# Attention stage of a graph network: one-hots and weighing one step ahead, a wave's chain over three steps, three banks of sums

## The edit

Two more tables go with the chunks: the place of the bank a chunk adds into, of the bank to clear next, and of the bank that is copied out stand in memory as offsets. There are three banks of sums instead of two, and TensorE clears the next one, with a matmul of a row of zeros in bf16, ahead of each sum; ACT only copies. The banks of queries go from four to three. DVE makes the one-hot of the next step and weighs the values of the next step, and the chain of a wave stands in three steps in place of two, with a lag of 9. TensorE takes the queries first in a step, in two halves, then the transposes, then the four sums.

```diff
+SUMS = 3
...
-        self.all = st.sb("chunks", [1, 2 * CHUNKS + 1], I32)
-        self.bin, self.bank = self.all[:, 0:CHUNKS], self.all[:, CHUNKS:2 * CHUNKS + 1]
+        self.all = st.sb("chunks", [1, 4 * CHUNKS], I32)
+        by_group = self.all[:, :].rearrange("p (g n c) -> p g n c", n=4, c=GS)
+        self.bank, self.next, self.bin, self.ended = (by_group[:, :, n, :] for n in range(4))
+
+    def sums(self, g):
+        return self.all[0:1, 4 * GS * g:4 * GS * g + 2 * GS]
+
+    def tiles(self, g):
+        return self.all[0:1, 4 * GS * g + 2 * GS:4 * GS * g + 3 * GS]
+
+    def kept(self, g):
+        return self.all[0:1, 4 * GS * g + 3 * GS:4 * GS * g + 4 * GS]
...
+                nc.vector.tensor_scalar(to.bank, of_group(turn_of, 0), float(8 - SUMS), 512.0, ALU.add, ALU.mult)
...
+                nc.vector.tensor_scalar(to.next, of_group(other, 0), float(9 - SUMS), 512.0, ALU.add, ALU.mult)
...
+                last = nc.vector.tensor_scalar(to.ended, of_group(other, 1), float(7 - SUMS), 512.0, ALU.add, ALU.mult)
+                last.then_inc(numbered, 1)
...
-LAG = 8
+LAG = 9
 RING = 16
-HOTS = 10
+HOTS = 11
 MSGS = 2
 VALS = 3
-BEHIND = 5
+BEHIND = 6
...
-        zeros = st.sb("zeros", [P, W])
+        nought = st.sb("nought", [1, P + W], BF)
...
+        def queries(c, hh):
+            return K.ps[1 + (2 * c + hh) % 3]
...
+                def place(i):
+                    if i >= HOTS:
+                        dve.wait_ge(summed, GS * (i - HOTS + 1))
+                    one_hot(nc, edges, K, hot[:, i % HOTS, :, :], i).then_inc(onehot, 1)
+
+                def multiply(c):
+                    j = c % (RING // GS)
+                    dve.wait_ge(queried, c + 1)
+                    dve.wait_ge(gathered[j], 16 * GS * (c // (RING // GS) + 1))
+                    if c >= 2:
+                        dve.wait_ge(scored, c - 1)
+                    for hh in range(2):
+                        V.tensor_tensor(
+                            prod[:, c % 2, hh * 2 * D:(hh + 1) * 2 * D].rearrange("p (c d) -> p c d", d=D),
+                            queries(c, hh)[:, 0:2 * D].rearrange("p (c d) -> p c d", d=D),
+                            rows[:, GS * j + 2 * hh:GS * j + 2 * hh + 2, 0:D], ALU.mult).then_inc(product if hh else halved, 1)
...
-                def rescale(v):
-                    k = v * B
-                    b = dve.value_load(BANK[0:1, k:k + 1], min_val=0, max_val=1)
+                def rescale(v, start):
                     dve.wait_ge(read, v)
-                    dve.wait_ge(summed, k)
-                    dve.wait_ge(zeroed, k - 1)
-                    bank = K.banks[:, bass.ds(b * 512 + 6 * 512, W)].rearrange("p (h d) -> p h d", d=DH + 1)
+                    dve.wait_ge(summed, v * B)
+                    bank = K.banks[:, bass.ds(start, W)].rearrange("p (h d) -> p h d", d=DH + 1)
...
-                V.memset(K.banks[:, 6 * 512:8 * 512], 0.0)
+                V.memset(K.banks[:, (8 - SUMS) * 512:8 * 512], 0.0).then_inc(cleared, 1)
+                place(0)
                 V.memset(acc[:, :], 0.0).then_inc(cleared, 1)
-                dve.wait_ge(cleared, 1)
                 for i in range(S + LAG):
-                    last, done = full(i - 1), full(i - 2)
-                    if i < S:
-                        if i >= 2:
-                            dve.wait_ge(turned, i - 1)
-                        if i >= HOTS:
-                            dve.wait_ge(summed, GS * (i - HOTS + 1))
-                        one_hot(nc, edges, K, hot[:, i % HOTS, :, :], i).then_inc(onehot, 1)
-                    if i >= LAG:
-                        weigh(i - LAG)
-                    if done:
-                        lower(done)
-                    if last is not None:
-                        peaks_of_rows(last)
-                    c = i - 2
-                    if 0 <= c < S:
-                        j = c % (RING // GS)
-                        dve.wait_ge(queried, c + 1)
-                        dve.wait_ge(gathered[j], 16 * GS * (c // (RING // GS) + 1))
-                        if c >= 2:
-                            dve.wait_ge(scored, c - 1)
-                        for hh in range(2):
-                            mul = V.tensor_tensor(
-                                prod[:, c % 2, hh * 2 * D:(hh + 1) * 2 * D].rearrange("p (c d) -> p c d", d=D),
-                                K.ps[1 + 2 * (c % 2) + hh][:, 0:2 * D].rearrange("p (c d) -> p c d", d=D),
-                                rows[:, GS * j + 2 * hh:GS * j + 2 * hh + 2, 0:D], ALU.mult)
-                        mul.then_inc(product, 1)
-                    if last is not None:
-                        carry(last)
-                    if 0 <= c < S:
-                        dve.wait_ge(product, c + 1)
-                        v, at = c // GW, c % GW * GS * HEADS
-                        if v >= 2 and at == 0:
-                            dve.wait_ge(flipped, v - 1)
-                        V.tensor_reduce(scores[:, v % 2, at:at + GS * HEADS],
-                                        prod[:, c % 2, :].rearrange("p (h d) -> p h d", d=DH),
-                                        AX.X, ALU.add).then_inc(scored, 1)
-                    if last is not None:
-                        shift(last)
-                    if done:
-                        rescale(done)
+                    one, two, three, four = (full(i - n) for n in range(1, 5))
+                    if four:
+                        starts = load(mybir.EngineType.DVE, edges.chunks.sums(GW * four), SUM_BANKS)
+                    if 0 <= i - 2 < S:
+                        multiply(i - 2)
+                    if two is not None:
+                        shift(two)
+                    if four:
+                        rescale(four, starts[0])
+                    if i + 1 < S:
+                        if i >= 1:
+                            dve.wait_ge(turned, i)
+                        place(i + 1)
+                    if one is not None:
+                        peaks_of_rows(one)
+                    if three:
+                        lower(three)
+                    if 0 <= i - 2 < S:
+                        score(i - 2)
+                    if 0 <= i + 1 - LAG < S:
+                        weigh(i + 1 - LAG)
+                    if one is not None:
+                        carry(one)
...
-                def values(g, banks, part):
+                def query(c, part, at):
+                    if part == 0:
+                        pe.wait_ge(copied, c + 1)
+                        if c >= 2:
+                            pe.wait_ge(product, c - 1)
+                    elif c >= 1:
+                        pe.wait_ge(halved, c)
+                    for n in (2 * part, 2 * part + 1):
+                        last = nc.tensor.matmul(queries(c, part)[:, n % 2 * D:(n % 2 + 1) * D],
+                                                hotT[:, c % 2, n * P:(n + 1) * P], tile_of(q, at[n]), start=True, stop=True)
+                    if part:
+                        last.then_inc(queried, 1)
+
+                def values(g, starts, others):
                     pe.wait_ge(weighed, g + 1)
                     pe.wait_ge(slotted, g + 1)
-                    for n in part:
+                    for n in range(GS):
                         k = GS * g + n
                         if k >= 2:
-                            pe.wait_ge(zeroed, k - 1)
+                            pe.wait_ge(kept, k - 1)
+                        nc.tensor.matmul(K.banks[:, bass.ds(others[n], W)], nought[0:1, 0:P], nought[0:1, P:P + W],
+                                         start=True, stop=True)
                         if k and k % B == 0:
                             pe.wait_ge(rescaled, k // B)
-                        nc.tensor.matmul(K.banks[:, bass.ds(banks[n] * 512 + 6 * 512, W)], hot[:, g % HOTS, n, :],
+                        nc.tensor.matmul(K.banks[:, bass.ds(starts[n], W)], hot[:, g % HOTS, n, :],
                                          K.spare[g % MSGS][:, n * W:(n + 1) * W],
                                          start=False, stop=True, skip_group_check=True).then_inc(summed, 1)
 
                 pe.wait_ge(cleared, 1)
                 for i in range(S + LAG):
-                    last, done = full(i - 1), full(i - 2)
+                    one, two, three = (full(i - n) for n in range(1, 4))
                     g = i - LAG
                     if 0 <= i - 1 < S:
-                        _, tiles = nc.values_load_multi_w_load_instructions(
-                            BIN[0:1, GS * (i - 1):GS * i], [mybir.EngineType.PE], min_val=0, max_val=NT - 1,
-                            skip_runtime_bounds_check_because="chunk_bins counts the tiles that end before a chunk, of all but the last")
+                        query(i - 1, 0, at)
+                    if i < S:
+                        to_come = load(mybir.EngineType.PE, edges.chunks.tiles(i), NT - 1)
+                    if two is not None:
```

(202 more changed lines are left out.)

## The program it belongs to

```python
def _ga_layer(h, src, dst, Wq, Wk, Wv, Wo, g, b):
    q = (h @ Wq).reshape(n, H, DK)
    k = (h @ Wk).reshape(n, H, DK)
    v = (h @ Wv).reshape(n, H, DV)
    e = jnp.sum(q[dst] * k[src], axis=-1) / np.sqrt(DK)
    m = jax.ops.segment_max(e, dst, num_segments=n)
    a = jnp.exp(e - m[dst])
    z = jax.ops.segment_sum(a, dst, num_segments=n)
    alpha = a / (z[dst] + 1e-09)
    msg = v[src] * alpha[:, :, None]
    agg = jax.ops.segment_sum(msg, dst, num_segments=n).reshape(n, H * DV)
    return _layer_norm(agg @ Wo + h, g, b)
```

## Where the time went without the edit

| | us |
|---|---|
| median of 3 runs | 7516.76 (7515.7 to 7518.22) |
| profiled execution, its own time | 7514.5 |
| its span | 7512.8 |
| PE, DVE, ACT, POOL busy in the span | 5151.3, 2817.6, 1775.8, 2144.2 |
| first and last sum of the attention stages (L2054) | 3408.6, 5463.8 |
| L2121 ACT copies a bank out, x832 | 324.6 busy, 390 ns each |
| L2123 ACT clears a bank, x832 | 328.0 busy, 394 ns each |
| L1007 POOL gathers rows, x832 | 866.3 busy, 912.2 idle before, 637.0 of it for DVE's product (L2022) |

### Its profile

How to read it: one execution, slowest core, us unless ns; L and a number is a source line. 1 busy time by engine, 2 the same in 40 slices (tenths; PEclk the granted TensorE clock), 3 DMA queues, 4 the chain that set the end, 5 groups by cost and what they waited for, 6 DMA issues and landing times. The chain is left out here.

```text
span 7512.8 us, 86978 instructions
## 1 busy us (share of the span) xinstructions
PE 5151.3 (69%) x21926; PEld 3443.6 (46%) x21975; DVE 2817.6 (38%) x6705; ACT 1775.8 (24%) x4567; POOL 2144.2 (29%) x2209
## 2 busy tenths in 40 slices
PE   3510959659783597956666666666667969898954
PEld 2410547315681146834444444444457844444433
DVE  4260679200423004155555545555534220202052
ACT  2210236000220002214444423444422210101020
POOL 3356010540244401414444305444300410000014
PEclk7555579769796697978888778888877989999966
DMA  0000023213562133637777527777611644243323
GB/s 14 1 1 1 1 93 140 81 59 112 166 198 78 64 104 99 198 128 249 233 230 234 175 69 246 242 236 230 185 50 40 201 152 150 105 137 116 112 71 113
DMA packets 484694, 960.56 MB, mean 128 GB/s; under 512 B 112649, under 2 KB 292468, under 8 KB 481718
## 3 DMA queue, kind: packets, MB, share of 16 engines
q1 hardware_dynamic: 324902, 640.53, 25.1%
q0 software_dynamic: 114208, 281.05, 12.8%
q10 hardware_dynamic: 45296, 35.56, 1.6%
HBM read 737.19 MB, written 219.73 MB: 127 GB/s over the span
## 5 line engine op out<-in xcount | busy, mean ns | idle before, releaser
L1180 PE MATMUL banks<-ring,xn 128*128 128x512 f32 (+1 forms) x3500 | 1445.0, 568 | 397.6 <-issue 277.4
L1180 PEld LDWEIGHTS banks<-ring,xn 128*128 128x128 f32 x3500 | 644.5, 196 | 1198.8 <-issue 1182.3
L1007 POOL DMA_INDIRECT rows<-pairs,idxr x832 | 866.3, 1041 | 912.2 <-DVE prod L2022 637.0
L383 POOL DMA_INDIRECT dst_table<-nodes_pay,nodes_row x392 | 378.8, 966 | 819.9 <-DVEq L1154 479.2
L383 POOL DMA_INDIRECT bin_table<-bins_pay,bins_row x392 | 401.2, 1023 | 591.5 <-ACTq L784 205.5
L2088 PE MATMUL banks<-agg,hotT 128*128 x1664 | 527.6, 474 | 0.6 <-issue 0.6
L2121 ACT ACTIVATE x<-banks x832 | 324.6, 390 | 638.3 <-PE banks L2054 410.8
L1191 ACT ACTIVATE agg<-banks 128x512 f32<-128x512 f32 (+1 forms) x70 | 34.8, 549 | 1721.5 <-PE banks L1180 1396.2
L2088 PEld LDWEIGHTS banks<-agg,hotT 128*128 128x128 f32 x1664 | 393.6, 249 | 66.4 <-issue 1.4
L2054 PE MATMUL banks<-nodes_pay,hot 128*128 128x264 f32 x832 | 304.0, 478 | 168.6 <-ACT banks L2123 81.9
L1637 PE MATMUL banks<-xT,w1r 128*128 128x128 f32 x3088 | 403.4, 283 | 21.2 <-DVE xT L1690 9.4
(11 more groups left out here) (369 smaller groups left out, 7715.1 us busy)
## 6 DMA issues: line engine op xcount, KB each, us to landing
ring<-adjacency SPq DMA_DIRECT2D x145, 1280.0 KB
spill<-rows SPq DMA_DIRECT2D x208, 512.0 KB
vals<-spill SPq DMA_DIRECT2D x208, 512.0 KB
w1r<-in_L_ffn_W SPq DMA_DIRECT2D x114, 512.0 KB
adjacency<-strips SPq DMA_DIRECT2D x13, 3200.0 KB
w1r<-in_L_ffn_w SPq DMA_DIRECT2D x65, 512.0 KB
rows<-home_rows SPq DMA_DIRECT2D x35, 640.0 KB
ring<-adjacency SPq DMA_DIRECT2D x25, 640.0 KB
```

What stands on the lines that cost most here:

```text
L383: self.nc.gpsimd.indirect_dma_start(self.table, bass.IndirectOffsetOnAxis(ap=self.row[:, c:c + 1], axis=0), self.pay[:, c * W:(c + 1) * W] ...
L1007: nc.gpsimd.indirect_dma_start(rows[:, row, :], None, table, bass.IndirectOffsetOnAxis(ap=idxr[:, at + g:at + g + 1], axis=0))\
L1180: last = nc.tensor.matmul(K.ps[2 * (g % 2) + o][:, 0:wd], x[:, t * D + o * P:t * D + (o + 1) * P], ring.buffer[:, n % R, 0:wd // cols, q * ...
```

## Measured

The kernel now needs 3.0% less time.

| | us |
|---|---|
| changed kernel, median of 4 runs | 7292.55 (7280.78 to 7299.35) |
| kernel before, median of 4 runs | 7516.23 (7513.27 to 7518.22) |
| ratio | 0.9701, 95% interval 0.9684 to 0.9718 |
| profiled execution of the changed kernel, and its span | 7299.35, 7297.6 |
| PE, DVE, ACT, POOL busy in its span | 5324.1, 2802.9, 1458.0, 2218.7 |

The kernel is 224 us faster. In the profiled runs the attention stage is 210 us shorter, so nearly all of it lies there.

The account below looks back on a forecast made before the run. Order, not work, was taken to bound the attention stage: steps falling from 8.99 to 7.25 us save 362 us in 208 steps, less 14 for lag is 348, so 7169 us, rounded to 7165, range 7070 to 7310.

Parts of the forecast that it names:

- Order, not work, bounds the stage: Attention stage, 208 steps of 8.99 us: no engine is full, so the order of hand-overs sets the time.
- All four steps of a wave come down to the shortest, 6.92 us: Attention stage: steps of 11.39, 9.99, 8.34 and 6.92 us all reach the shortest, saving 2.07 us each, 431 us in 208.
- Clears on PE, partly hidden: Attention stage: four clearings on PE per step cost a few tenths of a us each, partly hidden.
- The step at 7.25 us: Attention stage: a step falls from 8.99 to 7.25 us, saving 1.74 us times 208, 362 us.
- 6.65 us of transfers as a floor: Attention stage: DMA share 0.74 of 8.99 us is 6.65 us per step, which a step can hardly undercut.
- Two more steps of lag, about 14 us: Attention stage: the longer chain adds two steps of lag, costing about 14 us in all.
- The strongest way to end slower: Attention stage: PE limits, steps stay as long, 832 clearings cost 0.427 us each, 355 us more, 7872 us; chance of slower 0.04.

## Review

### Why the prediction was right in direction and range, and too high in its gain

The main cause: the change took the waits out of PE's path. Between 3500 and 4100 us PE's idle time per step fell from 2.92 to 0.95 us, while its work rose from 6.07 to 6.84 us; a step fell from 8.99 to 7.79 us. Its waits for one-hots went from 79.4 to 6.3 us in these 600 us, and those for ACT at the banks of sums from 57.8 to 9.9. Over the whole stage, from first to last sum of each layer, a step saved 1.16 us, 240.6 us in 208 steps. The kernel went from 7516.23 to 7292.55 us, a ratio of 0.9701 (0.9684 to 0.9718), where 7165 us was forecast, in a range of 7070 to 7310.

Point by point:

- **Order, not work, bounds the stage: right.** No engine was full before, and what went is idle time. With ACT's clears put back and the clearing matmuls gone, in the new order with three banks, the kernel took 7237.17 us. So the gain comes from the order and the third bank, which let PE run on; moving the clear to PE brought none of it. In the old order, leaving the clears out altogether took the time only to 7380.77 us.
- **All four steps of a wave come down to the shortest, 6.92 us: right for the two long ones.** On average over 44 waves they went from 10.79 and 10.22 us to 7.95 and 6.89, and the two short ones from 7.30 and 7.55 to 8.49 and 7.31. The 6.92 us were those of one wave; none but one of the four comes down to it on average. The step that grew holds the chain's last hand-over, from weights by weighing to the next product. Taking that wait away with one more step of lag brought no gain, 7333.04 us: other waits, of up to 4.9 us, took its place.
- **Clears on PE, partly hidden: right in kind.** They hold 1.19 us of PE per step; without any clear the kernel took 7216.55 us, 76 us less, 0.37 us per step.
- **The step at 7.25 us: too low, and this is the step that failed.** The forecast took 6.65 us of transfers as a floor and added an allowance for the clears and waits. PE's own work was the higher floor. It was 471.37/700 of 8.99 us before, 6.05 us per step; with the 1.19 us of clears that makes 7.24, so a step of 7.25 us left PE no wait at all, at the clock of before. Measured were 6.84 us of work and 0.95 us of waits. The transfers were no floor at 7.79 us: with unused transposes put into PE's wait they ran at 284 GB/s, where they had run at 270.
- **What PE's clock cost was left out of the step.** In 550 us of the changed kernel the granted clock was 0.90, so some 110 us went by at 1.2 GHz, where a sum takes 1.25 us and not 0.71. With half of the value traffic left out the clock was 0.99, PE's work per step 6.14 us in place of 6.89 in the same window, and the kernel took 7144.18 us, 148 us less. These 0.75 us of work are more than the 0.54 us by which the step was missed. With twelve unused transposes per wave put into PE's wait, and no wait taken away for any other engine, the clock was 0.96 and the kernel took 7210.13 us, 82 us less.
- **Two more steps of lag, about 14 us: too small.** The first sum came 19.0 us later after the first gather, and 11.8 us more lay between the sums of the two layers, 31 us for both.
- **The strongest way to end slower**, clears as an unhidden load on PE at unchanged steps, 7872 us, did not come: the steps did not stay as long as they were.

The clock fell in the kernel before as well: its granted share was 0.86 in its stretch. But PE was idle a third of the time there, so slow matmuls should have cost it less; no run measured that apart. The Trainium skill, page "TensorE: Matmul & The Clock Gate", section "HAM oscillation — how this bites in real kernels", describes a kernel whose matmuls wait for data again and again and run slow after each wait. This case's trace agrees in part: there are sums of 1.25 us in place of 0.71 behind a wait of 1.83 us and a second one of 0.62 us, but not behind each wait. In 550 us the changed kernel has 20 waits of PE of over 1.5 us and 113 us at the lower clock, and with half of the value traffic there are also 20 such waits, and 7 us.

Open: which part the third bank has in the gain, beside the order; and why a lighter DMA makes ACT and DVE hand over more evenly. PE's rows name no DMA as what it waits for.

### What to carry to other kernels

When a change takes the waits out of an engine's path, price the step by that engine's work, with what the change adds to it, at the clock it will be granted, and not by the shortest step seen before: here the clock of 0.90 cost 0.75 us of PE's work per step against 0.99, and the clears 0.37 us of time. Once TensorE is near its limit, a wait on it can count twice, as idle time and as slow matmuls behind it; unused work in one such wait gained 82 us. And a clear is cheapest on the engine that has room: on ACT, with three banks to hide it, the kernel was 55 us faster than with the clear on TensorE.

### What the runs showed of the hardware that was not expected

- Unused matmuls made the kernel faster: 7210.13 us with twelve transposes per wave put into a wait of PE, 7292.55 without.
- Waits of the same length did not always bring the clock down: with 20 waits of TensorE of over 1.5 us in 550 us it stood at the lower level for 113 us in the changed kernel, and for 7 us with half of the value traffic left out.
- In the run with one more step of lag ACT began a copy 3.58 us after its input was there, with nothing ahead of it, and the profile laid the wait to a DMA; 15 of 71 such copies were over 0.6 us late. At the same share of the DMA, 0.83, the changed kernel had 3 of 70, none later than 0.79 us. What ACT waited for stays open.
